# Value products in pairs, and a different order of the first two passes, in a gated cross-attention kernel

## The chip, the cores and the metric

The kernel runs on one core of one Trainium2 chip. The metric is device time in microseconds (us) of one execution; the median of three runs of the kernel before is 283.11 us (282.16 to 284.41).

## The reference

Eight batches of 256 rows of width 256 go through one gated layer: cross-attention onto a context of the same size, then a coupling network.

```python
x = x + tanh(g_xattn) * xattn(layernorm(x), ctx, ctx)   # 16 heads of 16, biases, softmax over 256 keys
x = x + tanh(g_ffn) * ffn(layernorm(x))

def xattn(query, key, value):
    q, k, v = proj(query, Wq, bq), proj(key, Wk, bk), proj(value, Wv, bv)
    p = softmax(q @ k.T / sqrt(16))
    return (p @ v) @ Wo.T + bo

def ffn(x):                                  # three cycles
    gf = global_net(x.mean(axis=1))
    for _ in range(3):
        tf = coupling_net(out)               # 256 -> 256 -> 128 -> 64 -> 1, gelu, sigmoid
        coupling = 0.1 + adaptive_range * (0.7 * gf + 0.3 * tf - 0.5) * 2
        out = out + coupling * twist(out)    # twist permutes four quarters of a row, with signs
```

## The kernel before, in words

Attention runs as a pipeline over the eight batches. Nine passes (`step`, with `st.base` from 1 to 9) follow a start that prepares batch 0 and most of batch 1. In pass s the stages work on different batches: A (batch s) transposes context and input and projects queries and keys; B (batch s-1) forms scores once to find each row's maximum, and projects values; C (batch s-2) forms scores again, with the maximum subtracted, takes exponentials and multiplies by values; D (batch s-3) normalizes, projects the output, adds the residual and takes row statistics; E (batch s-4) transposes the normalized rows for the network. A pass has eight slots (j = 0 to 7), each for one pair of head groups. A batch that doesn't exist leaves its stage out. After pass 9 a tail finishes batch 7 and runs the network for pairs of batches; the network's first products already run in passes 8 and 9.

Every engine has its own hand-written order, and semaphores tie them together.

- TensorE, in a slot: `scores` (lines 598 and 606: maxima product and exponential product, two row halves of the array side by side), then `times_values` (line 665: four products with 32 columns each, the four column strips of the array side by side; in fp32, so each is two matmuls) for the slot before, then one or more of the projections and transposes (lines 567, 561, 686, 676).
- VectorE: the maxima (line 1234), low parts of split operands (lines 1280, 1176), normalization, residual and statistics, and in pass 2 the split of the network's first weight (`split_w1`, lines 1224 and 1227).
- ScalarE: exponentials (line 1052) into `probs`, which has two buffers, and copies out of the accumulator banks.
- SP's queue issues nearly all transfers in the order written. The operands of the scores are stacked by transfers: per half of the heads three copies for queries and three for keys (line 316: two of the high part, one of the low part). `store_max` (line 352) writes the negated maxima of one half of the heads into the stacked queries; the scores of stage C wait for it at slots 0 and 4 (`max_stored`). `load` fetches input and context two batches ahead, `load_params` (lines 369 to 373) the network's weights.
- GpSimd: row scales and normalized rows; at the end of pass 1 it issues the loads of gates, in pass 2 of the network's biases.

Before pass 1, SP stacks batches 0 and 1 whole and loads batch 3; in pass 1 it then has `store_max` of batch 0, first half, and `load_params`. TensorE projects batch 1's keys ahead of pass 1.

Of the kernel before, what the change touches and what calls it, by code (L numbers as in the profile page):

```python
# [17 lines left out]
FP32 = mybir.dt.float32  # L18
# [5 lines left out]
P = 128  # L24
# [71 lines left out]
def build(nc, x, ctx_in, g_xattn, g_ffn, wq, bq, wk, bk, wv, bv, wo, bo,  # L96
          w1, b1, w2, b2, w3, b3, w4, b4, gw1, gb1, gw2, gb2, gw3, gb3, arange, out):
    with ExitStack() as stack:
# [68 lines left out]
        max_t = [sb(f"max_t{half}", [2 * HC * TC, P], F32R) for half in range(2)]  # L167
        probs = sb("probs", [P, 2, 4, S])
        o_t = sb("o_t", [P, 2, G, S])
# [123 lines left out]

        weight_bank = [pv_bank, misc[0], st_bank[0], st_bank[1]]

# [8 lines left out]
        def _(sp):  # L304
# [31 lines left out]
            def stack_keys(at, blocks):  # L336

                if at.base < RING:
                    sp.wait_ge(k_ones[at.ring], 1)
                sp.wait_ge(k_hi_done, at.count(2, 2))  # L340
                for o in blocks:
                    stack_part(at, k_st, 0, k_hi, o)
                    stack_part(at, k_st, 1, k_hi, o)
                sp.wait_ge(k_lo_done, at.count(2, 2))
                for o in blocks:
                    stack_part(at, k_st, 2, k_lo, o)
# [28 lines left out]
            load(At(2))  # L375
            for n in range(2):
                for o in range(C):
                    stack_queries(At(n), (o,))
                    stack_keys(At(n), (o,))
            load(At(3))  # L380

            def step(st):
                a, b, c = st.batch("A"), st.batch("B"), st.batch("C")
                a = a if st.base >= 2 else None
                if c:
                    store_max(c, 1)
                if a:
                    if a.base + 2 < B:
                        load(At(a.base + 2))
                    stack_queries(a, range(C))  # L390
                    stack_keys(a, range(C))
                if b:
                    store_max(b, 0)
                if st.base == 1:
                    load_params()

# [147 lines left out]
        def _(pe):  # L544
# [3 lines left out]
            def transpose_weight(i, psum):  # L548
                w = W_ORDER[i]
                pe.wait_ge(weight_in[w], 16 * C if w < 2 else 16)  # L550
                for ci in range(C):
                    for co in range(C):
                        last = nc.tensor.transpose(psum[:, ci * D + co * P:ci * D + (co + 1) * P],
                                                   w_raw[:, w, co, ci * P:(ci + 1) * P], ident[:, :])
                last.then_inc(w_tp_ready, 1)
# [54 lines left out]
            def max_bank_free(b, j, n):  # L610
# [3 lines left out]
                elif j >= 2:  # L614
                    pe.wait_ge(s1_maxed, 2 * j + n - 3)
                elif j == 1:
                    pe.wait_ge(w_t_copied, 4)
                    pe.wait_ge(w_lo_done, 2)

# [36 lines left out]
            def times_values(c, j):  # L656
# [7 lines left out]
                for i in range(4):  # L664
                    last = nc.tensor.matmul(pv_bank[SLOT * i:SLOT * (i + 1), g % 2 * S:(g % 2 + 1) * S],  # L665
                                            v_sl[:, c.u, t, 4 * g + i, :], probs[:, j % 2, 2 * (i % 2) + i // 2, :],
                                            start=(t == 0), stop=(t == TC - 1))
                last.then_inc(pv_done, 1)

            def transpose_max(st, at, half, use):  # L670
# [137 lines left out]
            def step(st):  # L808
                a, b, c, d, e = (st.batch(x) for x in STAGES)
                a = a if st.base >= 2 else None  # L810
                for j in range(8):
                    scores(b, c, j)
                    if j == 0 and d:
                        times_values(d, 7)
                    if j > 0 and c:
                        times_values(c, j - 1)
                    if j == 0:
                        if a:
                            transpose_context(st, a)
# [20 lines left out]
                    if j == 4:  # L840
                        if b:
                            transpose_max(st, b, 0, "max0")
                        if d:
                            project_y(st, d)
                    if j == 5 and b:
                        project_v(st, b, 0)
                    if j == 6:
                        if e and st.base < LAST:
                            transpose_state(st, e)
                        if b:  # L850
                            project_v(st, b, 1)
                    if st.base == B and 2 <= j < 2 + TP:
# [22 lines left out]
            project_q(Step(1), At(1))  # L875
            project_k(Step(1), At(1))

            run_steps(step)

            tail, last = Step(TAIL), At(B - 1)  # L880
            times_values(last, 7)
            transpose_outputs(tail, last, 0)
# [48 lines left out]
        def _(act):  # L931
# [77 lines left out]
            def split_q(a):  # L1009
                project_hi(a, 0, q_hi, q_ready, q_hi_done, misc[bank_of("q")])  # L1010

            def split_k(a):
                project_hi(a, 1, k_hi, k_ready, k_hi_done, misc[bank_of("k")])
# [28 lines left out]
            def step(st):  # L1042
                a, b, c, d, e = (st.batch(x) for x in STAGES)
                a = a if st.base >= 2 else None
                for j in range(8):
                    if c:
                        for i in range(2):
                            act.wait_ge(st_ready, c.count(16, 2 * j + i + 1))
                            if i == 0 and (c.base > 0 or j >= 2):
                                act.wait_ge(pv_done, c.count(8, j - 1))  # L1050
                            e_row = 1 - i
                            nc.scalar.activation(probs[:, j % 2, 2 * e_row:2 * e_row + 2, :].rearrange("p i s -> p (i s)"),  # L1052
                                                 st_bank[e_row][:, :], ACT.Exp, scale=DK ** -0.5).then_inc(exp_done, 1)
                    if j == 0:
                        if d:
                            copy_outputs(d, 1)
# [21 lines left out]
                    if j == 6 and b:  # L1078
                        copy_values(b)
                    if j == 7 and e and st.base < LAST:  # L1080
                        copy_state(e, misc[bank_of("x2_t")])
                    if st.base == B:
# [21 lines left out]
            split_q(At(0))  # L1104
            split_k(At(0))
            copy_x_t(At(1))
            copy_weight(2, weight_bank[2])
            copy_weight(3, weight_bank[3])
            copy_context(At(1))
            split_q(At(1))  # L1110
            split_k(At(1))

# [56 lines left out]
        def _(dve):  # L1169
# [14 lines left out]
            def prepare_values():  # L1184

                weight_lo(2)
                dve.wait_ge(bias_in, 16 * 6)
# [131 lines left out]
            def step(st):  # L1319
                a, b, c, d, e = (st.batch(x) for x in STAGES)  # L1320
                a = a if st.base >= 2 else None
                for j in range(8):
# [6 lines left out]
                    if j == 0 and d:  # L1329
                        norm_outputs(d, 0)  # L1330
                    if j == 0 and st.base == 1:
                        low_k(At(1))
                    if j == 1 and a:
# [8 lines left out]
                    if j == 4 and a:  # L1342
                        low_k(a)
                    if j == 5 and d:
                        residual_sum(d)
                    if j == 6 and d:
                        output_statistics(d)
                    if st.base == 1 and j == 7:
                        prepare_signs()
                    if st.base == 2:  # L1350
                        split_w1(j)
# [20 lines left out]
            input_statistics(At(2))  # L1372
            low_q(At(1))

# [121 lines left out]
```

## Time and profile before

| | us |
|---|---|
| median of three runs | 283.11 |
| profiled execution | 281.21 |
| its span, first to last instruction | 279.1 |
| TensorE busy (matmuls) | 249.7 |
| VectorE busy | 189.2 |
| ScalarE busy | 168.3 |
| GpSimd busy | 120.9 |

Busy times are sums over the span, in which stages with different limits follow each other; the passes are best read one by one. Pass 1 begins at 18.39 us of the span, pass 2 at 35.13, pass 3 at 54.91, and pass 9 ends at 204.12. "PEld" is TensorE's weight load, "clock" the share of full speed that TensorE was granted, and "issue" time in which an engine waited for nothing that the profile shows. A line of several instructions is merged: its length is from the first start to the last end.

### The profile page before, as it was taken

How to read it: one execution, taken by the hardware profiler on the slowest of the kernel's cores; microseconds unless marked ns; L12 is line 12 of the kernel's file. 1: busy time of each engine (PE TensorE's matmuls, PEld its weight loads, DVE VectorE, ACT ScalarE, POOL GpSimd, SP SyncE). 2: the span in 40 equal slices, each digit the busy share in tenths (PEclk: the TensorE clock that was granted, in tenths of full speed). 3: DMA queues.
4: the chain of work that ended last, by engine and by line, in shares of the span. 5: the costliest groups of instructions: out<-in, count | busy, mean ns of one | idle time of the engine just before them, and what ended most of it. 6: DMA issues, size and time to landing. Idle time of an engine off the chain costs nothing.

```text
span 279.1 us, 5632 instructions
## 1 busy us (share of the span) xinstructions
PE 249.7 (89%) x1934; PEld 168.7 (60%) x1934; DVE 189.2 (68%) x475; ACT 168.3 (60%) x364; POOL 120.9 (43%) x157
## 2 busy tenths in 40 slices
PE   7775499999999999999999999999799898999950
PEld 7664366667677676667667656656475565566520
DVE  5579468897997887887877883730310439897476
ACT  2450066566666766766766775586675645676691
POOL 4599307424234434433510510391291699980000
PEclk9996569999999999999999999999999999999995
DMA  5755632423224224105104100000000000000025
GB/s 161 250 200 188 160 117 99 148 80 136 99 82 150 81 80 168 62 8 174 56 7 170 61 2 5 0 4 2 0 2 0 0 0 0 4 0 1 2 101 201
DMA packets 24591, 21.36 MB, mean 77 GB/s; under 512 B 3786, under 2 KB 24522, under 8 KB 24554
## 3 DMA queue, kind: packets, MB, share of 16 engines
q1 hardware_dynamic: 23460, 20.34, 21.8%
q10 hardware_dynamic: 576, 0.52, 0.6%
q0 software_dynamic: 528, 0.14, 0.6%
q8 instruction: 16, 0.26, 0.4%
q14 instruction: 11, 0.09, 0.1%
HBM read 5.97 MB, written 2.10 MB: 29 GB/s over the span
## 4 chain that ended last, share of the span: by engine, by line
PE 77%; SPq 6%; ACT 6%; DVE 5%; issue 3%; DMA 2%; DVEq 1%; POOL 0%; ACTq 0%; POOLq 0%
PE bank L567 18%; PE bank L665 12%; PE bank L598 10%; PE bank L708 9%; PE bank L737 7%; SPq L316 5%; PE bank L561 5%; PE bank L606 5%; PE bank L728 4%; PE bank L746 2%; PE bank L686 2%; DMA q_st<-max_t 2%; PE bank L862 1%; DVE x L1415 1%; PE bank L758 1%
## 5 line engine op out<-in xcount | busy, mean ns | idle before, releaser
L1234 DVE TENSOR_REDUCE neg_max<-bank 128x2 f32<-128x512 f32 x128 | 82.1, 684 | 27.7 <-PE bank L598 27.7
L1052 ACT ACTIVATE probs<-bank 128x512 f32<-128x512 f32 x128 | 69.8, 601 | 22.0 <-PE bank L606 22.0
L598 PE MATMUL bank<-k_st,q_st 63*128 63x256 f32 x256 | 48.7, 324 | 8.7 <-DMA q_st<-max_t 3.9
L598 PEld LDWEIGHTS bank<-k_st,q_st 63*128 63x128 f32 x256 | 34.5, 197 | 24.5 <-issue 15.9
L606 PE MATMUL bank<-q_st,k_st 64*128 64x256 f32 x256 | 47.4, 314 | 1.3 <-ACT probs L1052 1.3
L665 PE MATMUL bank<-probs,v_sl 128*32 128x256 f32 x512 | 41.3, 395 | 0.0
L456 POOL TENSOR_TENSOR var_eps<-mean_var_all,eps 128x2 f32<-128x2 f32 x8 | 1.6, 194 | 82.5 <-DVE mean_var_all L1275 82.5
L606 PEld LDWEIGHTS bank<-q_st,k_st 64*128 64x128 f32 x256 | 33.3, 189 | 4.2 <-issue 2.8
L737 PE MATMUL bank<-v_sl,w_sb 128*128 128x512 f32 x48 | 23.6, 613 | 0.6 <-ACT probs L977 0.5
L502 POOL TENSOR_SCALAR xr<-x,mean_var_all,rstd_all 128x256 f32<-128x256 f32 x16 | 23.0, 1442 | 0.0
L456 POOL TENSOR_TENSOR var_eps<-mean_var,eps 128x2 f32<-128x2 f32 x8 | 1.6, 195 | 38.4 <-DVE mean_var L1258 38.3
L493 POOL TENSOR_SCALAR x2n<-x,mean_var_all,rstd_all 128x256 f32<-128x256 f32 x14 | 17.1, 1227 | 0.7
L471 POOL TENSOR_SCALAR xn<-x_in,mean_var,rstd 128x256 f32<-128x256 f32 x14 | 17.0, 1224 | 0.7
L1264 DVE SCALAR_TENSOR_TENSOR x<-bank,tanh_g,x_b 128x512 f32<-128x512 f32 x8 | 6.0, 744 | 16.8 <-PE bank L567 16.8
L507 POOL TENSOR_SCALAR tw<-xr 128x128 f32<-128x128 f32 x32 | 17.0, 554 | 0.7
L567 PE MATMUL bank<-x_t,wqo 128*128 128x256 f32 x64 | 15.8, 390 | 0.9 <-ACT x_t L1007 0.9
L970 ACT ACTIVATE v_sl<-bank,b_sb 128x512 f32<-128x512 f32 x24 | 15.2, 687 | 1.7 <-PE bank L728 1.7
L665 PEld LDWEIGHTS bank<-probs,v_sl 128*32 128x32 f32 x512 | 10.2, 108 | 9.0 <-issue 0.7
L977 ACT ACTIVATE probs<-bank,b_sb 128x512 f32<-128x512 f32 x12 | 8.2, 687 | 12.0 <-PE bank L737 11.9
L567 PE MATMUL bank<-wqo,o_nt 128*128 128x256 f32 x64 | 15.2, 381 | 0.0
L962 ACT ACTIVATE q_hi<-bank,bqk 128x256 fp32r<-128x256 f32 x16 | 6.7, 470 | 12.9 <-PE bank L567 12.9
L567 PEld LDWEIGHTS bank<-x_t,wqo 128*128 128x128 f32 x64 | 11.5, 190 | 4.8 <-issue 3.5
(190 smaller groups left out, 507.7 us busy)
## 6 DMA issues: line engine op xcount, KB each, us to landing
q_st<-q_hi SPq DMA_DIRECT2D x32, 128.0 KB, 2.1
k_st<-k_hi SPq DMA_DIRECT2D x32, 128.0 KB, 2.1
x_in<-in_x_dram SPq DMA_DIRECT2D x8, 256.0 KB, 2.8
c_in<-in_ctx_dram SPq DMA_DIRECT2D x8, 256.0 KB, 3.3
q_st<-q_lo SPq DMA_DIRECT2D x16, 128.0 KB, 2.1
k_st<-k_lo SPq DMA_DIRECT2D x16, 128.0 KB, 2.3
out_dram<-x SPq DMA_DIRECT2D x8, 256.0 KB, 2.2
q_st<-max_t SPq DMA_DIRECT2D x32, 8.0 KB
```

The lines of the kernel that those rows point to most:

```text
L471: last = nc.gpsimd.tensor_scalar(xn[:, t, :], x_in[:, a.n(), t, :], mean_var[:, t, 0:1], rstd[:, t:t + 1], ALU.subtract, ALU.mult)
L493: last = nc.gpsimd.tensor_scalar(x2n[:, t, :], x2[:, d.n(), t, :], mean_all[:, d.n(), t:t + 1], rstd_all[:, d.n(), t:t + 1], ALU.subtract, ...
L502: last = nc.gpsimd.tensor_scalar(xr[:, b, t, :], x2[:, b, t, :], mean_all[:, b, t:t + 1], rstd_all[:, b, t:t + 1], ALU.subtract, ALU.mult)
L507: last = nc.gpsimd.tensor_scalar(tw[:, b, :, to * Q:(to + 1) * Q], xr[:, b, :, of * Q:(of + 1) * Q], factor, None, ALU.mult)
L567: last = nc.tensor.matmul(psum, lhs_t, rhs, start=(i == 0), stop=(i == len(pairs) - 1))
L598: return nc.tensor.matmul(psum[:, t * S:(t + 1) * S], q_st[b.ring][rows, j, t * P:(t + 1) * P], k_st[b.ring][rows, j, :], start=True, stop ...
L606: return nc.tensor.matmul(st_bank[e][:, i * S:(i + 1) * S], k_st[c.ring][rows, 2 * g + i, t * P:(t + 1) * P], q_st[c.ring][rows, 2 * g + i ...
L665: last = nc.tensor.matmul(pv_bank[SLOT * i:SLOT * (i + 1), g % 2 * S:(g % 2 + 1) * S], v_sl[:, c.u, t, 4 * g + i, :], probs[:, j % 2, 2 * ...
L708: last = nc.tensor.matmul(uv_psum(n)[:, :], x_part[p % 2][ci][:, k // TC, k % TC * P:(k % TC + 1) * P], w_part[:, ci, :], start=(i == 0), ...
L737: last = nc.tensor.matmul(l2_bank[:, :], w2_sb[:, ci, :], h1[n % 2][:, ci, :], start=(ci == 0), stop=(ci == C - 1))
L1052: nc.scalar.activation(probs[:, j % 2, 2 * e_row:2 * e_row + 2, :].rearrange("p i s -> p (i s)"), st_bank[e_row][:, :], ACT.Exp, scale=DK ...
L1234: nc.vector.tensor_reduce(neg_max[:, j // 4, i, j % 4, :], max_psum(b, j, i)[:, :].rearrange("p (t s) -> p t s", t=TC), AX.X, ALU.max, neg ...
```

## The change

- `times_values` of two slots run one behind the other in slots 0 (last pair of the batch before), 2, 4 and 6, instead of one in each slot; `probs` gets four buffers. The output projection of stage D moves from slot 4 to 5, the residual to slot 6 and its statistics to 7; both halves of the value projection of stage B move to slot 7.
- The two copies of batch 0's high keys per half of the heads are issued by ScalarE instead of SP: the first half's behind its split of the keys, the second's behind batch 1's context copy.
- Batch 1's keys are projected in slot 0 of pass 1, behind the first scores. Batch 1's low queries, low keys and the value weight's low part are made in slots 0, 1 and 2 of pass 1.
- SP stacks batch 1 inside pass 1, half by half, and stores batch 0's first maxima between the two halves; the loads of batch 3 follow. `load_params` moves to pass 2, between the stacks of batch 2 and the store of batch 1's first maxima.
- Signs are prepared in pass 2, `split_w1` runs in pass 3. The two later weights are transposed through other banks, with waits on the first two.

```diff
-        probs = sb("probs", [P, 2, 4, S])
+        probs = sb("probs", [P, 4, 4, S])
...
-        weight_bank = [pv_bank, misc[0], st_bank[0], st_bank[1]]
+        weight_bank = [pv_bank, misc[0], pv_bank, misc[0]]
... SP: stack_keys
+                if at.base > 0:
                 sp.wait_ge(k_hi_done, at.count(2, 2))
                 for o in blocks:
                     stack_part(at, k_st, 0, k_hi, o)
                     stack_part(at, k_st, 1, k_hi, o)
... SP: order
-            for n in range(2):
-                for o in range(C):
-                    stack_queries(At(n), (o,))
-                    stack_keys(At(n), (o,))
-            load(At(3))
+            for o in range(C):
+                stack_queries(At(0), (o,))
+                stack_keys(At(0), (o,))
             def step(st):
                 if c:
                     store_max(c, 1)
+                if st.base == 1:
+                    stack_queries(At(1), (0,))
+                    stack_keys(At(1), (0,))
+                    store_max(b, 0)
+                    stack_queries(At(1), (1,))
+                    stack_keys(At(1), (1,))
+                    load(At(3))
                 if a:
                     if a.base + 2 < B:
                         load(At(a.base + 2))
                     stack_queries(a, range(C))
                     stack_keys(a, range(C))
-                if b:
+                if st.base == 2:
+                    load_params()
+                if b and st.base > 1:
                     store_max(b, 0)
-                if st.base == 1:
-                    load_params()
... TensorE: transpose_weight, values, slots
+                if i >= 2:
+                    pe.wait_ge(w_t_copied, 2)
+                    pe.wait_ge(w_lo_done, 1)
...
-                elif j == 1:
-                    pe.wait_ge(w_t_copied, 4)
-                    pe.wait_ge(w_lo_done, 2)
...
+            def times_value_pair(c, j):
+                times_values(c, j)
+                times_values(c, j + 1)
...
                     if j == 0 and d:
-                        times_values(d, 7)
-                    if j > 0 and c:
-                        times_values(c, j - 1)
+                        times_value_pair(d, 6)
+                    if j in (2, 4, 6) and c:
+                        times_value_pair(c, j - 2)
                     if j == 0:
+                        if st.base == 1:
+                            project_k(st, At(1))
...
-                        if d:
-                            project_y(st, d)
-                    if j == 5 and b:
+                    if j == 5 and d:
+                        project_y(st, d)
+                    if j == 6 and e and st.base < LAST:
+                        transpose_state(st, e)
+                    if j == 7 and b:
                         project_v(st, b, 0)
-                    if j == 6:
-                        if e and st.base < LAST:
-                            transpose_state(st, e)
-                        if b:
-                            project_v(st, b, 1)
+                        project_v(st, b, 1)
...
-            project_k(Step(1), At(1))
...
-            times_values(last, 7)
+            times_value_pair(last, 6)
... ScalarE
+            def stack_first_keys(o):
+                act.wait_ge(k_ones[0], 1)
+                act.wait_ge(k_hi_done, 2)
+                for i in range(2):
+                    act.dma_start(k_st[0][i:P:PARTS, o * HC // 2:(o + 1) * HC // 2, :].bitcast(FP32),
+                                  k_hi[:, 0, o, :].bitcast(FP32)).then_inc(stacked[0][o], 16)
...
-                            if i == 0 and (c.base > 0 or j >= 2):
-                                act.wait_ge(pv_done, c.count(8, j - 1))
+                            if i == 0 and (c.base > 0 or j >= 4):
+                                act.wait_ge(pv_done, c.count(8, j - 3))
...
             split_k(At(0))
+            stack_first_keys(0)
             copy_x_t(At(1))
+            copy_context(At(1))
+            stack_first_keys(1)
             copy_weight(2, weight_bank[2])
             copy_weight(3, weight_bank[3])
-            copy_context(At(1))
             split_q(At(1))
-            split_k(At(1))
... VectorE, slots
-                    if j == 0 and st.base == 1:
-                        low_k(At(1))
+                    if st.base == 1:
+                        if j == 0:
+                            low_q(At(1))
+                        if j == 1:
+                            low_k(At(1))
+                        if j == 2:
+                            weight_lo(2)
...
-                    if j == 5 and d:
+                    if j == 6 and d:
                         residual_sum(d)
-                    if j == 6 and d:
+                    if j == 7 and d:
                         output_statistics(d)
-                    if st.base == 1 and j == 7:
+                    if st.base == 2 and j == 7:
                         prepare_signs()
-                    if st.base == 2:
+                    if st.base == 3:
                         split_w1(j)
```

## Rows read from the trace of the kernel before

**Rows 1.** Busy time by pass: length, PE, PEld, DVE, ACT, POOL, clock, DMA share, GB/s.

```profile
18.39:35.13 16.74, 8.38 (x46) 6.09 (x46) 12.51 (x30) 1.68 (x4) 11.61 (x14) 0.64 0.59 179
35.13:54.91 19.78, 19.73 (x168) 13.00 (x168) 16.19 (x35) 12.40 (x27) 8.64 (x14) 0.88 0.39 125
54.91:75.39 20.48, 20.16 (x193) 13.73 (x192) 17.49 (x40) 13.38 (x28) 5.57 (x8) 1.00 0.32 108
116.48:137.03 20.55, 20.37 (x196) 14.12 (x196) 17.00 (x39) 14.04 (x33) 8.05 (x11) 1.00 0.24 81
157.60:180.56 22.96, 22.04 (x190) 14.53 (x191) 15.30 (x32) 14.75 (x35) 5.24 (x7) 1.00 0.01 3
180.56:204.12 23.56, 21.69 (x158) 13.28 (x158) 6.52 (x16) 16.00 (x37) 11.82 (x14) 1.00 0.01 2
```

**Rows 2.** Chain of waits at the end of pass 1: start us, us, what.

```profile
28.99 0.64 SPq L352
...
29.67 5.37 DMA q_st<-max_t
...
35.13 0.55 PE bank L598
```

**Rows 3.** Timeline of ScalarE, pass 1: start us, us, engine line operation, tiles, count.

```profile
25.90 0.25 ACT L1019 CAST max_t<-bank 32x128 fp32r<-32x128 f32 x1 [6.57 <-PE bank L676]
```

**Rows 4.** Timeline of the SP queue, passes 1 and 2.

```profile
30.27 0.40 SPq L369 DMA_DIRECT2D w_sb<-in_L_ffn_cn_w_dram  x1
...
33.14 0.47 SPq L373 DMA_DIRECT2D gw_sb<-in_L_ffn_gc_w_dram  x1
...
44.60 2.52 SPq L316 DMA_DIRECT2D q_st<-q_hi  x4
...
52.36 1.15 SPq L352 DMA_DIRECT2D q_st<-max_t  x2
```

**Rows 5.** Timeline of TensorE, second half of pass 1.

```profile
25.80 0.80 PE L598 MATMUL bank<-k_st,q_st 63*128 63x256 f32 x4
...
28.82 0.79 PE L567 MATMUL bank<-wkv_hi,ct_hi 128*128 128x256 f32 x2
...
30.40 0.79 PE L598 MATMUL bank<-k_st,q_st 63*128 63x256 f32 x4
```

**Rows 6.** Timeline of VectorE, pass 1.

```profile
18.55 0.84 DVE L1280 SCALAR_TENSOR_TENSOR q_lo<-bank,bqk,q_hi 128x256 fp32r<-128x256 f32 x2
...
21.29 3.67 DVE L1234 TENSOR_REDUCE neg_max<-bank 128x2 f32<-128x512 f32 x6
```

**Rows 7.** Timeline of TensorE, pass 2, slot 1.

```profile
38.70 1.08 PE L665 MATMUL bank<-probs,v_sl 128*32 128x256 f32 x8
```

**Rows 8.** Timeline of TensorE, pass 6, slot 1 and the pass end.

```profile
119.68 0.64 PE L665 MATMUL bank<-probs,v_sl 128*32 128x256 f32 x8
...
120.25 0.66 PE L561 MATMUL bank<-ident,xn 128*128 128x128 f32 x4
...
136.21 0.64 PE L665 MATMUL bank<-probs,v_sl 128*32 128x256 f32 x8
...
137.03 0.35 PE L598 MATMUL bank<-k_st,q_st 63*128 63x256 f32 x1 [0.18 <-issue]
```

**Rows 9.** Timelines of one value group in narrower stretches, matmuls and weight loads.

```profile
119.92 0.40 PE L665 MATMUL bank<-probs,v_sl 128*32 128x256 f32 x4
...
119.67 0.15 PEld L665 LDWEIGHTS bank<-probs,v_sl 128*32 128x32 f32 x7
```

**Rows 10.** Instructions of lines 1224 and 1227: duration ns min/median/max, first and last start.

```profile
L1224 DVE TENSOR_SCALAR uv_hi<-w_sb,ones x2: 344/350/356, 37.7 to 40.2; 128x256 fp32r<-128x256 f32 x2
...
L1227 DVE SCALAR_TENSOR_TENSOR uv_lo<-w_sb,ones,uv_hi x2: 475/476/476, 49.0 to 50.6; 128x256 fp32r<-128x256 f32 x2
```

**Rows 11.** Timeline of TensorE, pass 9, slot 6.

```profile
198.20 0.50 PE L606 MATMUL bank<-q_st,k_st 64*128 64x256 f32 x4 [0.76 <-ACT probs L1052]
...
199.94 0.73 PE L708 MATMUL bank<-uv_hi,q_hi 128*128 128x512 f32 x2 [0.67 <-DVE q_lo L1298]
```

More of the change, by code:

```diff
@@ L339, in stack_keys @@
                     sp.wait_ge(k_ones[at.ring], 1)
[L340 to L343, printed above, removed]
+                if at.base > 0:
+                    sp.wait_ge(k_hi_done, at.count(2, 2))
+                    for o in blocks:
+                        stack_part(at, k_st, 0, k_hi, o)
+                        stack_part(at, k_st, 1, k_hi, o)
                 sp.wait_ge(k_lo_done, at.count(2, 2))
@@ L665, in times_values @@
                     last = nc.tensor.matmul(pv_bank[SLOT * i:SLOT * (i + 1), g % 2 * S:(g % 2 + 1) * S],
-                                            v_sl[:, c.u, t, 4 * g + i, :], probs[:, j % 2, 2 * (i % 2) + i // 2, :],
+                                            v_sl[:, c.u, t, 4 * g + i, :], probs[:, j % 4, 2 * (i % 2) + i // 2, :],
                                             start=(t == 0), stop=(t == TC - 1))
                 last.then_inc(pv_done, 1)
+            def times_value_pair(c, j):
+                times_values(c, j)
+                times_values(c, j + 1)
             def transpose_max(st, at, half, use):
@@ L1048, in step @@
                             act.wait_ge(st_ready, c.count(16, 2 * j + i + 1))
-                            if i == 0 and (c.base > 0 or j >= 2):
-                                act.wait_ge(pv_done, c.count(8, j - 1))
+                            if i == 0 and (c.base > 0 or j >= 4):
+                                act.wait_ge(pv_done, c.count(8, j - 3))
                             e_row = 1 - i
-                            nc.scalar.activation(probs[:, j % 2, 2 * e_row:2 * e_row + 2, :].rearrange("p i s -> p (i s)"),
+                            nc.scalar.activation(probs[:, j % 4, 2 * e_row:2 * e_row + 2, :].rearrange("p i s -> p (i s)"),
                                                  st_bank[e_row][:, :], ACT.Exp, scale=DK ** -0.5).then_inc(exp_done, 1)
                     if j == 0:
+                        if st.base == 1:
+                            split_k(At(1))
                         if d:
@@ L1077, in step @@
                             copy_max(b, 0, "max0")
[L1078 to L1081, printed above, removed]
+                    if j == 7:
+                        if e and st.base < LAST:
+                            copy_state(e, misc[bank_of("x2_t")])
+                        if b:
+                            copy_values(b)
                     if st.base == B:
@@ L1184, in prepare_values @@
             def prepare_values():
-                weight_lo(2)
                 dve.wait_ge(bias_in, 16 * 6)
@@ L1330, in step @@
                         norm_outputs(d, 0)
-                    if j == 0 and st.base == 1:
-                        low_k(At(1))
+                    if st.base == 1:
+                        if j == 0:
[4 more added lines that the diff above has]
+                            weight_lo(2)
                     if j == 1 and a:
@@ L1372, in _ @@
             input_statistics(At(2))
-            low_q(At(1))
             run_steps(step)
```

## Prediction

> **What bounds the kernel now.** I first read the busy time by pass [rows 1]. The kernel walks the batches in nine passes; a full one takes 20.48 to 20.55 us, of which TensorE is busy 20.16 to 20.37: it is the bound there, at the full clock (1.00). VectorE has 17.0 to 17.5 us of work in the same time, so a faster TensorE has about 3 us before VectorE takes over. The first pass is another matter: 16.74 us with TensorE busy 8.38, a clock of 0.64 and DMA at a share of 0.59. The chain of waits says what ends it [rows 2]: the store of batch 0's first maxima is issued by the SP queue at 28.99, its second half lands 5.37 us after its issue, and only then (35.13) does pass 2 start. The maxima themselves were copied out by 26.15 [rows 3]: the store sat 2.8 us behind stack copies, at 2.52/4 = 0.63 us each, and behind the loads of batch 3 [rows 4].
>
> **First pass.** ScalarE takes four of SP's stack copies (two per half of the heads). At 0.63 each SP gets 2.5 us back, and ScalarE pays 2.5, half of it ahead of batch 1's x copy. Behind these issues on ScalarE stand batch 1's x and context copies, two weight copies and its query split; VectorE takes up the last only after its first maxima, so they cost no more than the x copy's 0.5 below. Moving batch 1's key projection behind the first scores takes 1.6 us of TensorE out of the way (one row of value blocks, six matmuls, takes 28.82 to 30.40 = 1.58 at half clock [rows 5]; the keys' twelve at full clock the same). Scores can therefore start at 18.39 - 1.6 + 0.5 (the later x copy) = 17.3. From there VectorE sets the pace, from about 18.0: eight pairs of maxima at 3.67/3 = 1.22 each, and now between them the low parts of queries and keys (0.84 each), a weight's low part and the split (0.6 each, as one reduction) [rows 6]: 9.8 + 2.9 = 12.7, so maxima end near 30.7; four pairs and all four others are done at 25.8, so batch 0's first half is copied near 26.5, hardly later than before. What changes is the store: SP is done with six copies of batch 1 by then and issues it at once, ahead of the other six and of the loads, which are needed only later. At 2 to 3 us to land it is there by 30. Next late is TensorE: the last scores need the banks of the sixth pair (28.2), and both value projections now follow them (28.8), 2 x 1.58 at half clock, so pass 2 starts near 32.0 (30.6 if the clock were up). Against 35.13 that is 3.1 us.
>
> **Second pass, and what takes it back.** The parameters' five loads move from the end of SP's first pass to the second, ahead of the store of batch 1's first maxima, which TensorE needs at the head of pass 3. Before, SP's queue from the first query copy to that store ran without a gap: 44.60 to 52.36, 7.76 us, and the store had landed by 54.91 at the latest (2.55) [rows 4, 1]; pass 3 started exactly then. So SP was already just in time. Now 30.27 to 33.61 = 3.34 us of loads come between (2.5 if all five go at the 0.4 to 0.47 of the rows shown). Query copies began 9.47 us into pass 2. A value group leaves slot 1 (1.0 at half clock, 1.08 busy [rows 7]), and part of the slow clock goes, so I take 8.2: 32.0 + 8.2 + 7.76 = 48.0 for the end of the stacks, 50.5 to 51.3 for the store, 53.0 to 53.9 for its landing. TensorE would be ready near 50 (19.78 less 1.0 for the value group, which the pass gets rid of to the next one, less some 0.7 of slow clock). It waits about 3.4 us, pass 3 starts near 53.4 instead of 54.91, and of 3.1 us won 1.5 remain. After a wait like this the clock can fall: it averaged 0.64 over the first pass with its gaps, and at 38.70, in slot 1 of pass 2, a value group still took 1.08 against 0.64 [rows 7, 8]. If it falls for as long, 35.13 to about 39.7, half of 4.6 us is lost; if it holds, nothing: 0 to 2.3 us. I take 1.0, since VectorE's own work covers a part of it.
>
> **Value products in pairs.** A group of four products runs as two sets of four concurrent matmuls. They start at 119.68 and 119.92, and the next operation at 120.25 [rows 8, 9]: 0.24 per set, then 0.33, so 0.09 is what the change of shape costs. A pair is four sets, 4 x 0.24 + 0.09 = 1.05 instead of 2 x 0.57 = 1.14: 0.09 won. Nothing else streams less. A second gain is at the pass end: slot 7 holds only scores and values, 136.21 to 137.03 = 0.82 instead of 0.57, since the next scores wait for the exponentials and maxima of slot 7, and the next group starts 0.16 later as well. Putting both value projections there covers it: 0.4. Output projection, state transpose and residual move by a slot without a new wait that I can find (the odd slots keep 1.7 us, over the two exponentials' 1.2). A full pass: 4 x 0.09 + 0.4 = 0.75. The bounds of a pair are 0.33 (drain and last set both hidden) and -0.06 (below). Passes 5 to 7: 3 x 0.75 = 2.2.
>
> **Passes 3 and 4.** The split of w1 moves from pass 2, which has no outputs to normalize, into pass 3: 4 x 0.34 + 4 x 0.475 = 3.3 us [rows 10] on a VectorE with 17.5: 20.8 against TensorE's 19.75. That debt is paid in passes 3 and 4 and takes about 1.4 us of the 2 x 0.75 that the two would win. Together 0.1.
>
> **Passes 8 and 9.** Pass 8 has the pairs and the same slot 7: 0.8. In pass 9 TensorE waits 0.76 for exponentials and 0.67 for a low part [rows 11]; the output projection, moved one slot on, falls into these. The pairs lengthen ScalarE's way to the second low part by about 0.2: net 1.2. The residual of batch 6 now comes behind that low part, 1.2 us later; its normalized rows are needed some 2 us after the pass ends and still meet that.
>
> **Sum** against the profiled execution (281.21; span 279.1 and 2.1 around it): -1.5 + 1.0 - 0.1 - 2.2 - 0.8 - 1.2 = -4.8. This execution is 1.9 below the median of 283.11, to which I apply the same difference: **278.3 us**.
>
> **Rivals.**
> - *The second pass gives back little.* TensorE's clock is up by 29, pass 2 starts at 30.6, the parameters are issued in 2.5 us: pass 3 starts near 51, 4 us early, the wait is under 2 us and the clock holds. -4.0 - 4.3 = -8.3: 274.8. For it: the bound of 2.55 for a landing is one from above. Against: scores at 30.40 still took 0.79, as at 25.80, after work with few gaps between [rows 5].
> - *Weight loads do not hide in a pair.* If the second group's eight loads (0.15 us [rows 9]) have to wait until the first group's matmuls end, each of the 32 pairs loses 0.06 instead of winning 0.09. 32 x 0.15 = 4.8 worse: 283.1, no change. Against: the loads of a group's second set are done while its first set is in flight, seven in 0.15 us. The Trainium skill, TensorE: Matmul & The Clock Gate, section Part 3 (The mechanism), says that a weight load overlaps matmuls in flight only where it goes to other row groups; these tiles differ in columns alone. By that rule no second set could load early; this trace shows it doing so, which leaves the rival a small chance.
> - *The parameters' landing holds the store: slower.* Place: head of pass 3. If the store, behind 0.56 MB on the same queue, needs 5.37 us after its second issue as it did behind two loads, it lands at 51.2 + 0.6 + 5.4 = 57.2, 2.3 later than before, with the whole 2.3 of slow clock behind it: +4.6 - 4.3 = +0.3, 283.4; with a longer hold, slower one for one. It decides from a landing at about 56.9 on. For it: the same five loads with the same queue. Against: behind stack copies alone a store landed in 2.55 at most, and GpSimd's gate broadcasts, which the code puts at the end of pass 1, are not there a second time.
>
> **Chances.** Forecast 0.50 (276 to 280.5: the store's landing, clock and pair bounds), small give-back 0.20, unhidden loads 0.13, slower 0.12, something unseen 0.05 (half of it slow). About 1% (2.8 us) is what a measurement of this kernel tells from no change. Faster by over 1% (below 280.3): 0.46 + 0.20 = 0.66. Within 1%: 0.04 + 0.13 + 0.07 + 0.02 = 0.26. Slower: 0.05 + 0.03 = 0.08. The range takes in the first two cases and the better half of the third: 273.5 to 282. The forecast alone: 276 to 280.5.
>
> **What will show it.** Start of pass 2 near 32, released by a projection and not by a store; SP's parameter loads between key copies and store, and pass 3's first scores waiting some 3 us for that store; clock in the slices after it. Sets of a pair 0.24 apart, next operation 0.33 behind the last. Full passes near 19.8, pass 3 and 4 over 20, pass 9 near 22.4. A pass 3 that starts with no wait, full passes below 19.5 or still at 20.5 would each prove a step wrong.

## The result and the profile after

The changed kernel takes 278.17 us (median of 4 runs, 277.63 to 278.66) against 283.76 for the kernel before beside it (282.16 to 285.75), with a measured ratio of 0.986, 95% interval 0.982 to 0.991, faster by 1.4%. The forecast was 278.3. The plain quotient of the two medians is 0.980; the ratio of 0.986 belongs to about 282.0 for the kernel before, which is what three later comparisons gave it (medians of 281.68, 282.00 and 282.13). So 278.17 is 3.5 to 5.6 us below the kernel before, depending on which of its medians is taken.

The two profiled executions are closer: 281.21 and 278.66, 2.55 apart, the one below every run of its kernel in this comparison, the other the slowest of its four. Against this pair the forecast's sum of -4.8 is 2.2 too large, and most of what follows is about where these 2.2 went.

Busy time by pass of the changed kernel, columns as in [rows 1] (a clock of 1.00 is 2.4 GHz, 0.50 is 1.2). Line numbers in rows are each kernel's own.

```profile
17.34:32.34 15.00, 9.85 (x58) 7.56 (x58) 13.82 (x31) 2.14 (x6) 12.49 (x16) 0.71 0.33 104
32.34:53.43 21.09, 17.18 (x160) 12.24 (x159) 15.08 (x35) 13.02 (x28) 10.06 (x16) 0.96 0.57 185
53.43:76.27 22.84, 21.12 (x191) 15.07 (x192) 18.99 (x47) 13.63 (x28) 3.79 (x6) 0.93 0.29 96
76.27:96.10 19.83, 19.83 (x196) 14.52 (x196) 16.42 (x40) 13.60 (x31) 7.83 (x9) 1.00 0.32 110
96.10:116.49 20.39, 19.90 (x196) 14.53 (x195) 16.93 (x42) 14.76 (x35) 8.25 (x11) 1.00 0.32 107
116.49:136.80 20.31, 19.89 (x195) 14.54 (x196) 16.41 (x38) 14.22 (x33) 8.01 (x10) 1.00 0.24 82
136.80:156.62 19.82, 19.82 (x194) 14.50 (x194) 15.11 (x31) 13.79 (x32) 4.57 (x6) 1.00 0.25 83
156.62:179.17 22.55, 21.78 (x191) 14.96 (x190) 15.35 (x32) 14.86 (x34) 4.72 (x6) 1.00 0.01 3
179.17:201.11 21.94, 21.31 (x158) 13.50 (x158) 6.00 (x17) 16.27 (x35) 11.48 (x15) 1.00 0.01 2
```

Passes 4 and 7 take 19.83 and 19.82, all of it TensorE: the full pass as forecast (19.8). Passes 5 and 6 have the same TensorE work (19.90, 19.89) and are half a microsecond longer; pass 3 is three longer. Against the kernel before, pass 2 starts 2.79 earlier, pass 3 1.48 earlier, pass 4 0.88 *later*, pass 8 0.98 earlier, and pass 9 ends 3.01 earlier.

The chain of waits around the start of pass 3 (start us, us, what; line 576 is projections, 607 scores, 671 value products):

```profile
47.93 2.47 PE bank L576 x16
50.40 3.03 issue
53.43 0.35 PE bank L607
...
54.16 1.67 PE bank L671 x16
```

And the SP queue in the second pass (lines 370 to 374 are the parameters, 353 the store of maxima; the last row merges the two issues of this store, the second of which starts at 51.6, with those of a later one):

```profile
47.04 1.25 SPq L316 DMA_DIRECT2D k_st<-k_lo  x2
48.33 0.59 SPq L370 DMA_DIRECT2D w_sb<-in_L_ffn_cn_w_dram  x1
...
50.50 0.47 SPq L374 DMA_DIRECT2D gw_sb<-in_L_ffn_gc_w_dram  x1
51.01 8.26 SPq L353 DMA_DIRECT2D q_st<-max_t  x4
```

TensorE is ready at 50.40 and idles 3.03 us for a store that SP could have issued at 48.33. The wait is shown as "issue", for nothing else of the profile ends in it; that it is the store is settled by the first experiment. Behind it the pair of value products takes 1.67 instead of 1.00. At the start of pass 4 the same queue is late once more, with no parameters ahead of the store:

```profile
71.24 0.60 SPq L316
71.84 0.04 issue
71.89 1.91 SPq L316
73.80 0.04 issue
73.85 0.57 SPq L353
74.41 0.04 issue
74.46 1.72 DMA q_st<-max_t
76.18 0.09 issue
76.27 0.35 PE bank L607
```

One stack copy takes 1.91 instead of 0.60 us, the store comes that much later, and TensorE waits 1.72 us for the store's landing. Passes 6 and 7 begin with shorter waits, shown as "issue" again, behind two copies that take 2.40 and 2.31 instead of 1.25 us (SP queue, then TensorE's timeline):

```profile
107.75 2.40 SPq L316 DMA_DIRECT2D q_st<-q_lo  x2
...
132.00 2.31 SPq L316 DMA_DIRECT2D k_st<-k_lo  x2
```

```profile
116.49 0.35 PE L607 MATMUL bank<-k_st,q_st 63*128 63x256 f32 x1 [0.49 <-issue]
...
136.80 0.35 PE L607 MATMUL bank<-k_st,q_st 63*128 63x256 f32 x1 [0.42 <-issue]
```

### The profile page after: what moved, and what is told of

Same layout as the page of the kernel before. It is cut to its first block, busy times and chain, and to the rows that moved or that the text cites. A ratio compares the mean times of both kernels' runs of the same rounds, so it can differ in the third digit from the quotient of the medians.

```text
span 276.5 us, 5632 instructions
## 1 busy us (share of the span) xinstructions
PE 246.0 (89%) x1934; PEld 172.1 (62%) x1934; DVE 187.2 (68%) x475; ACT 169.5 (61%) x364; POOL 120.6 (44%) x157
## 3 DMA queue, kind: packets, MB, share of 16 engines
q1 hardware_dynamic: 22884, 19.82, 21.6%
## 4 chain that ended last, share of the span: by engine, by line
PE 73%; DVE 10%; ACT 5%; issue 4%; SPq 3%; DVEq 1%; POOL 1%; DMA 1%; ACTq 1%; POOLq 0%
PE bank L576 17%; PE bank L671 10%; PE bank L719 9%; PE bank L607 9%; PE bank L748 7%; PE bank L570 5%; PE bank L615 4%; DVE neg_max L1255 4%; PE bank L739 4%; SPq L316 3%; PE bank L697 2%; PE bank L757 2%; PE bank L873 1%; DVE x L1440 1%; PE bank L769 1%
## 5 line engine op out<-in xcount | busy, mean ns | idle before, releaser
L615 PE MATMUL bank<-q_st,k_st 64*128 64x256 f32 x256 | 46.6, 311 | 0.0
L671 PE MATMUL bank<-probs,v_sl 128*32 128x256 f32 x512 | 34.9, 391 | 0.0
L615 PEld LDWEIGHTS bank<-q_st,k_st 64*128 64x128 f32 x256 | 32.7, 187 | 2.5 <-issue 2.4
L508 POOL TENSOR_SCALAR xr<-x,mean_var_all,rstd_all 128x256 f32<-128x256 f32 x16 | 22.0, 1380 | 0.0
L671 PEld LDWEIGHTS bank<-probs,v_sl 128*32 128x32 f32 x512 | 13.5, 110 | 10.2 <-ACT probs L1070 0.4
L576 PE MATMUL bank<-wqo,o_nt 128*128 128x256 f32 x64 | 15.9, 390 | 0.0
L748 PEld LDWEIGHTS bank<-v_sl,w_sb 128*128 128x128 f32 x48 | 8.1, 189 | 9.7 <-issue 6.7
```

Of the source, the lines that this page charges most:

```text
L508: last = nc.gpsimd.tensor_scalar(xr[:, b, t, :], x2[:, b, t, :], mean_all[:, b, t:t + 1], rstd_all[:, b, t:t + 1], ALU.subtract, ALU.mult)
L576: last = nc.tensor.matmul(psum, lhs_t, rhs, start=(i == 0), stop=(i == len(pairs) - 1))
L615: return nc.tensor.matmul(st_bank[e][:, i * S:(i + 1) * S], k_st[c.ring][rows, 2 * g + i, t * P:(t + 1) * P], q_st[c.ring][rows, 2 * g + i ...
L748: last = nc.tensor.matmul(l2_bank[:, :], w2_sb[:, ci, :], h1[n % 2][:, ci, :], start=(ci == 0), stop=(ci == C - 1))
```

## The experiments

**The store ahead of the parameters.** In the changed kernel only the order of two issues in SP's second pass:

```diff
-                if st.base == 2:
-                    load_params()
                 if b and st.base > 1:
                     store_max(b, 0)
+                if st.base == 2:
+                    load_params()
```

> The changed kernel with one thing moved: in the second pass the SP queue issues the parameters' five loads behind the store of batch 1's first maxima instead of ahead of it. Theory (the loads cost SP 2.64 us of issue ahead of the store, and the wait of 3.03 us at the head of pass 3 is that and the store's landing): the store is issued near 48.4, pass 3 starts near 50.8 instead of 53.43, the clock does not fall behind it, and pass 3 itself loses the 1.1 us in which value products took 1.74 instead of 1.07. Part of this goes into VectorE's 19 us of work in pass 3; I expect pass 4 to start 2.5 to 3.5 us earlier and the time to be 274.5 to 276 against 278.2. Rival (VectorE's split of w1 bounds pass 3, the wait at its head is cover for it): pass 3 starts early but is as much longer, 277.5 to 278.5. Rival (the landing, not the issue, is late): the wait stays above 2 us and the time stays.

Measured: 273.81 us, ratio to the kernel before 0.972 (0.966 to 0.977). Passes 2 and 3 by busy time, and TensorE's row at the start of pass 3:

```profile
32.42:50.51 18.09, 16.95 (x161) 11.96 (x160) 13.88 (x32) 12.92 (x28) 8.66 (x14) 0.99 0.53 171
50.51:70.80 20.29, 19.52 (x191) 14.14 (x192) 19.18 (x45) 13.64 (x28) 4.81 (x6) 1.00 0.42 136
```

```profile
50.51 0.35 PE L607 MATMUL bank<-k_st,q_st 63*128 63x256 f32 x1 [0.38 <-issue]
```

The wait falls from 3.03 to 0.38, the clock in pass 3 is 1.00, and pass 4 starts at 70.80 instead of 76.27: 5.5 us, more than the 2.5 to 3.5 expected, and 4.4 in the medians (4.2 by the two ratios). About 1.0 of the 5.5 is not this edit's: the wait at pass 4 is 0.74 here instead of 1.72, as the slow copy ahead of it is less slow. Order of issue, not the landing, was late; and VectorE's 19.18 us fit into the pass, so both rivals fall.

**The store from another queue.** ScalarE issues the first-maxima stores of batches 1 to 7, and SP does not:

```diff
-                if b and st.base > 1:
-                    store_max(b, 0)
...
+                    if j == 5 and b and st.base > 1:
+                        store_first_max(b)
```

> The changed kernel with the store of each batch's first maxima (batches 1 to 7) issued by ScalarE in slot 5, behind that slot's exponentials, instead of by SP at the end of its pass. Theory (the SP queue's stack copies are just in time since the pairs made the passes shorter, and the store is the last in that queue): the waits at the starts of pass 3 (3.03), pass 4 (1.72), pass 6 (0.49) and pass 7 (0.42) shrink; the second halves of the stacks become the next thing due, so a full pass with a late stack copy may keep a part. Passes 4 to 7 near 19.85 each; time 271.5 to 274.5. ScalarE pays two issues of about 0.6 us in a pass in which it has 3 us to spare. Rival (the waits at the pass starts are for exponentials or maxima and only look like the store): no change, 277.5 to 279. Rival (the issues on ScalarE delay the exponentials and TensorE waits in the middle of the pass): full passes 20.5 or longer, 279 or more.

Measured: 272.47 us, ratio 0.968 (0.963 to 0.973), as the first theory had it. Passes 3 to 6 by busy time:

```profile
51.06:71.01 19.95, 19.61 (x192) 14.16 (x192) 18.95 (x44) 13.31 (x28) 4.81 (x6) 1.00 0.42 135
71.01:91.15 20.14, 20.14 (x196) 14.66 (x196) 17.68 (x46) 14.01 (x32) 8.24 (x10) 1.00 0.32 108
91.15:110.99 19.84, 19.84 (x197) 14.53 (x196) 16.48 (x39) 14.21 (x33) 8.08 (x10) 1.00 0.34 110
110.99:130.83 19.84, 19.84 (x197) 14.52 (x196) 16.47 (x39) 14.21 (x33) 8.08 (x10) 1.00 0.25 83
```

No pass waits for a store any more. In this execution, too, single stack copies of passes 5 and 6 are slow (2.17 and 1.96 us for two instead of 1.25), and they cost nothing, for nothing urgent stands behind them. The one wait left at a pass start is 0.25 us for a low part of the keys, at pass 4. The store's place in SP's queue is what the changed kernel loses, at pass 3 and after. Of the 5.7 us between the medians the one moved line of the first experiment has 4.4; the other 1.3 are not clear of the scatter of the two kernels' runs (272.34 to 274.17 and 272.08 to 273.04), and what is said of the passes after it rests on the waits that are gone.

**The two halves of the change alone.** First the kernel before with the pairs and their slots only:

```diff
-                    if j > 0 and c:
-                        times_values(c, j - 1)
+                    if j in (2, 4, 6) and c:
+                        times_value_pair(c, j - 2)
...
+                    if j == 7 and b:
+                        project_v(st, b, 0)
+                        project_v(st, b, 1)
```

> The kernel before with the value products in pairs and the moves of slots that go with them, nothing of the first and second pass. Forecast's theory (pairs and the filled slot 7 are worth 0.75 us in each full pass and 0.8 and 1.2 in passes 8 and 9): full passes 19.8, the time 283.8 - 6 = 277.5 to 278.5. Theory after the result (SP's queue gives a part back wherever a copy in it is late): passes 19.8 only where no stack copy of that pass is over 2 us, 20.3 elsewhere; pass 9 shorter by 1.6; 279 to 281. Rival (pairs win nothing, the gain was all of the front): 283 to 284.

Then the changed kernel with that taken out again, so that first pass, parameters and w1 alone are moved.

> The changed kernel without the pairs and without the moves of slots that go with them: key copies by ScalarE, key projection and store in the new order, parameters and the split of w1 one pass later. Forecast's theory: pass 3 starts 1.5 us earlier, 1.0 goes into the slow clock and about 1.4 into VectorE's work in passes 3 and 4: no gain, 283 to 284.5 against 283.8. Rival (the front's gain survives and the pairs brought only the rest): 280 to 282. Rival (alone it is a loss, as pass 3's wait and low clock cost more than the 1.5): 284.5 to 286.

Measured: pairs alone 279.38 us, 0.993 (0.990 to 0.996), within 279 to 281, with passes 3 to 7 of 19.83 to 20.22; front alone 284.80, 1.010 (1.006 to 1.014), a loss, as its last rival had it. Multiplied they give 1.003, and the whole change has 0.986: each half needs the other. With pairs alone, pass 2 takes 22.13 us instead of 19.78: the split of w1 is still in it, and from 47 to 51 VectorE is busy throughout while TensorE has 2.63 of 4.00 us and waits for maxima (busy time of that stretch, and TensorE's row):

```profile
47.00:51.00 4.00, 2.63 (x33) 1.42 (x29) 4.00 (x9) 2.88 (x7) 4.00 (x8) 1.00 0.54 175
```

```profile
49.90 0.38 PE L598 MATMUL bank<-k_st,q_st 63*128 63x256 f32 x1 [1.27 <-DVE neg_max L1238]
```

TensorE idles 1.37 us in that pass, against 0.05 before. The rest of the 2.35 is clock: 0.78 over the pass instead of 0.88, and 0.70 from 51.0 to its end, behind that wait.

With the front alone, the value projections stand in slots 5 and 6 of the first pass, and TensorE reaches the end early and waits for the last maxima. The second pass begins at 33.50 at the half clock (granted clock 0.50 until 39.12) and takes 22.94 us. Its last 2.67 are once more the wait behind the parameters, and the clock falls after that too (0.63 from 56.44 to 61.00). TensorE's rows at the starts of passes 2 and 3:

```profile
33.50 0.55 PE L607 MATMUL bank<-k_st,q_st 63*128 63x256 f32 x1 [1.47 <-DVE neg_max L1251]
...
56.44 0.55 PE L607 MATMUL bank<-k_st,q_st 63*128 63x256 f32 x1 [2.67 <-issue]
```

In the whole change the two projections in slot 7 lie in just the first of these gaps, and pass 2 begins at 32.34.

**Pairs without slots, slots without pairs**, both on the kernel in which ScalarE stores. The first puts single groups back, with two buffers of `probs`, and leaves slot 7 filled; the second keeps pairs and puts the other operations back.

> The kernel in which ScalarE issues the store of the first maxima (272.47 us, full passes 19.84), with the value products one group per slot again and everything else, the filled slot 7 too, left as it is. Forecast's size (a pair wins 0.09, four pairs a pass): full passes 20.20, the time 2.5 to 3 us longer. Reading of the trace after (a pair wins 0.13): full passes 20.36, 3.5 to 4 us longer. Rival (pairs win nothing, all of the 0.70 per pass is slot 7): full passes 19.85, same time.

> The kernel in which ScalarE issues the store of the first maxima, pairs kept, but value projections back in slots 5 and 6, output projection in 4, residual and statistics in 5 and 6, as before. Forecast's size (the empty slot 7 costs 0.4): full passes 20.25. Remainder of the trace (0.70 less 4 x 0.13): 20.02 to 20.05. In both the first pass ends with TensorE waiting some 1.5 us for the last maxima, as in the kernel with the front alone, and the second pass starts at the half clock, 1.5 to 2.5 us more. Together 274.5 to 277. Rival (slot 7 costs nothing beside pairs, and the first pass has time to spare): 272.5 to 273.5.

Measured: 278.26 (0.986) and 281.18 (0.998) against 272.47. Both are misses: every reading expected a part of the gain to stay with one of the halves. Pairs alone also lose at the end of the first pass, as expected: TensorE waits 1.47 us for the last maxima, and pass 2 has a clock of 0.85. A full pass with slots alone, with pairs alone, and of the kernel with the front alone, which has neither (there SP still issues the store):

```profile
114.18:134.92 20.74, 20.69 (x195) 14.20 (x194) 16.86 (x40) 14.07 (x32) 8.05 (x10) 1.00 0.24 80
```

```profile
113.92:134.62 20.70, 19.95 (x196) 14.63 (x195) 16.61 (x39) 14.18 (x32) 8.05 (x10) 1.00 0.24 83
```

```profile
119.82:140.37 20.55, 20.37 (x194) 14.12 (x195) 16.71 (x39) 14.05 (x33) 8.09 (x11) 1.00 0.24 81
```

Neither 20.55, slots alone 20.74, pairs alone 20.70, both 19.84. The columns tell why. With pairs alone TensorE's work falls to 19.95, but slot 7, which has no value group now, is only scores, and the next scores wait for its maxima (TensorE's timeline):

```profile
115.41 0.35 PE L605 MATMUL bank<-k_st,q_st 63*128 63x256 f32 x1 [0.75 <-DVE neg_max L1263]
```

With slots alone that wait is gone, none for a buffer of `probs` shows in a full pass, and TensorE's work grows to 20.69: some operations that stood next to others now stand alone between scores. The transposed maxima in slot 4, for one, hold the next scores back by 0.34 us there, and 0.13 go by to the output projection behind them in the kernel with neither (two rows of TensorE's timeline of each):

```profile
126.46 0.28 PE L680 MATMUL bank<-ident,max_parts 128*32 128x128 f32 x1
126.80 0.35 PE L605 MATMUL bank<-k_st,q_st 63*128 63x256 f32 x1
```

```profile
132.26 0.28 PE L682 MATMUL bank<-ident,max_parts 128*32 128x128 f32 x1
132.39 1.89 PE L576 MATMUL bank<-wqo,o_nt 128*128 128x256 f32 x8
```

That is 0.21 of the 0.32 by which the work grew over the kernel with neither; the rest was not taken apart.

**The three edits of the first pass**, each undone on the kernel in which ScalarE stores (272.47): batch 0's key copies back on SP; batch 1's keys projected ahead of the pass; batch 0's store behind all copies and loads.

> The kernel in which ScalarE issues the store of the first maxima, with batch 0's first key copies back on the SP queue (four copies of 0.6 us). Theory (SP's queue stands on the way to the first scores and to the store of the first pass): first scores 0.6 to 1.2 us later, pass 2 starts 1 to 2 us later, 273.5 to 274.5. Rival (VectorE's maxima set the first pass, and ScalarE's issues cost its copies as much as they save SP): within 0.5 us, 272 to 273.

> The kernel in which ScalarE issues the store of the first maxima, with batch 1's keys projected and split ahead of the first pass again. Forecast's theory (the twelve matmuls stand ahead of the first scores: 1.6 us): scores start 1.3 to 1.6 us later, and since VectorE's maxima then run without a gap the second pass starts 1 to 1.6 us later: 273.5 to 274.2. Rival (the first scores wait for stack copies, not for TensorE, and the projection hides in that wait): 272 to 273.

> The kernel in which ScalarE issues the later stores of first maxima (272.47 us), with batch 0's store, which SP issues in the first pass, put back behind all twelve stack copies of batch 1 and the loads of batch 3. Theory (undoing ScalarE's key copies cost nothing and undoing the key projection 0.8, so the place of this store is what won the first pass): the store is issued 4 to 5 us later (six copies at 0.6, two loads at 0.5), near 32, lands at 34.5 to 37, the second pass starts 2 to 4 us later with a fallen clock behind it: 275 to 277.5. Rival (the first pass is bound by VectorE's maxima and the projections behind them, and the store has 3 us to spare): 272.3 to 273.3.

Measured: 272.66, 273.24 and 275.56 us. ScalarE's key copies are worth 0.2 us, which these runs do not tell from nothing; the key projection 0.8 (0.6 against the 272.66 measured beside it), less than the 1 to 1.6 expected: with it ahead, scores start at 19.25 instead of 18.02 and pass 2 at 33.52 instead of 33.09. The place of the store is worth 3.1. For the last, SP's row of the store, TensorE's row at the start of pass 2, and the clock behind it:

```profile
29.33 7.93 SPq L353 DMA_DIRECT2D q_st<-max_t  x4
```

```profile
33.95 0.35 PE L605 MATMUL bank<-k_st,q_st 63*128 63x256 f32 x1 [1.60 <-issue]
```

```profile
33.95:35.50 1.55, 1.55 (x15) 1.20 (x17) 1.04 (x2) 1.01 (x3) 0.00 (x0) 1.00 0.00 0
35.50:39.00 3.50, 3.50 (x24) 2.45 (x26) 2.83 (x5) 2.92 (x8) 0.00 (x0) 0.51 0.14 44
33.95:54.49 20.54, 19.76 (x158) 13.48 (x158) 13.72 (x31) 12.55 (x27) 8.67 (x14) 0.83 0.35 114
```

Only 0.9 to 1.5 us of the loss is a later start (33.95 against 33.09 in the kernel in which ScalarE stores, 32.49 in the next experiment's run, which is alike up to there); pass 2 takes 20.54 us instead of 17.97 and 18.67, much of it at half the clock. The store is issued at 29.33 and not near 32 as expected, 1.7 us later than with ScalarE's stores (27.63). Its second half follows at 30.0 and the scores begin at 33.95: if they wait for it, as the theory has it, it lands about 4 us after its issue behind the two loads, as it landed after 5.37 behind them in the kernel before [rows 2]. No run moved the loads alone.

**The split of w1 over two passes**, on the same kernel:

```diff
-                    if st.base == 3:
-                        split_w1(j)
+                    if st.base in (3, 4) and j % 2:
+                        split_w1(4 * (st.base - 3) + j // 2)
```

> The kernel in which ScalarE issues the store of the first maxima, with the eight pieces of w1's split spread over passes 3 and 4 (four each, in the odd slots) instead of all in pass 3. Forecast's theory (3.3 us more in pass 3 put VectorE over TensorE and cost 1.4 us in passes 3 and 4): 0.7 to 1.4 us less, 271 to 271.8. Reading of the traces since (with no wait at its head pass 3 takes 19.95, TensorE busy 19.61 and VectorE 18.95: the split fits): no change, 272.2 to 272.8.

Measured: 272.13 us, 0.966 (0.961 to 0.971): 0.3 less, between the two expectations and within what the runs scatter. Pass 3 is 19.57 instead of 19.95 and pass 4 19.85 instead of 20.14, 0.7 together, of which pass 2, 18.67 instead of 17.97 at a lower clock in this execution, hides a part or all. So the split's place costs 0.7 us at most. This is the shortest time of all runs, not told apart from 272.47 and 272.66; all three beat both kernels.

## Why the prediction was right, and where it was not

**First pass: right in its sum, wrong in its shares.** Scores start at 17.34 (17.3 forecast), pass 2 at 32.34 (32.0), released by the value projections at half clock. But the 2.5 us that ScalarE takes off SP were not what mattered, nor much of the 1.6 of the key projection; the store's place is, as the prediction also said. SP has time to spare ahead of that store (its queue in the changed kernel):

```profile
22.54 0.53 SPq L316 DMA_DIRECT2D k_st<-k_lo  x1
26.88 1.24 SPq L353 DMA_DIRECT2D q_st<-max_t  x2
```

It sits idle for 3.8 us until the maxima are copied, so 2.5 us less to issue bring the store no earlier.

**Second pass: right.** Wait 3.03 (3.4), start of pass 3 53.43 (53.4), TensorE ready at 50.40 (50). The loads took 2.64 us to issue, not the 3.34 of the sum. The rival in which little is given back had a pass 2 from 30.6 and a clock that holds, and neither came; its time, 274.8, is nearly reached by the kernel with the store ahead, 273.81, in another way: the price of that order was 4.4 us, and one moved line recovers it.

**The clock at pass 3** was mis-sized. From the first scores of the pass to those of slot 1 it takes 53.43 to 57.85 = 4.42 us; the same stretch of pass 5, with no wait ahead, takes 96.09 to 98.90 = 2.81. That is 1.6 lost, at a granted clock of 0.61, where 1.0 was taken from a range of 0 to 2.3.

**VectorE's debt from w1's split, 1.4 us: wrong.** With no late store passes 3 and 4 take 19.95 and 20.14 us, and spreading the split makes them 0.7 shorter at most. In the changed kernel nothing of the debt is left: pass 3 without its wait (1.72) and the clock's 1.6 is 19.5, pass 4 is 19.83. The step added 3.3 us to VectorE's 17.5 [rows 1, 10]; the pass has 18.95. Durations in the rows overlap: in VectorE's timeline of the kernel in which ScalarE stores, a high part is followed by the next operation after 0.26 us (54.63 to 54.89), a low part after 0.39 (64.81 to 65.20), 2.6 us for the eight, and the last low part runs in pass 4. The rest of the difference was not looked into.

**SP's queue in passes 3 to 7: the missed step.** "SP was already just in time" was written of pass 2 and not carried on. In the four passes of the changed kernel whose successor waits, the scores begin 2.41 to 2.44 us after the store's first issue; after passes 4 and 7 they begin 3.01 and 3.02 after it and wait for nothing. So the slack there is 0.6. In the kernel before it was 0.1 in pass 2 (52.36 to 54.91) and 1.5 in passes 4 and 6 (92.03 to 95.93, 133.11 to 137.03). Copies slow by 1.2 in its pass 5 left 0.3 and cost nothing. Shorter passes take most of this slack, and then a slow copy ends in a wait: 1.72, 0.49 and 0.42 us, 2.6 together. Passes 5 to 7 gained 1.14 instead of 2.2 (before: 61.66 from 95.94 to 157.60; after: 60.52), and passes 3 and 4 together lost 1.6 where -0.1 and the clock's 1.0 were forecast. The tally: -4.8 in the sum, 2.6 for these waits, -1.4 for the debt that was not there, 0.6 more for the clock, 0.4 for pass 8 below, makes -2.6; the two executions are 2.55 apart. Two misses of opposite sign partly cancel in it, which is luck.

**Pairs and slot 7: right in their total, 0.71 against 0.75, wrong as a sum of two.** In the trace after, the operation behind a pair starts 1.01 us after it (117.15 to 118.16) instead of 2 x 0.57, so a pair gives 0.13, not 0.09. But the two gains cannot be had one by one: each alone makes the pass 0.15 to 0.19 longer, and both together 0.71 shorter.

**Pass 8** gave 0.41 instead of 0.8; why was not looked into. **Pass 9** gave 1.62, and 0.46 of it went back behind its end, where by the code a pair leaves one group more to the tail: 1.16 net, against 1.2.

**The rivals.** Weight loads do hide: the sixteen matmuls of a pair, with sixteen loads that all go to the same rows, take 1.01 us to the next operation, where two groups took 1.14 and the rival asked for 1.20. The Trainium skill, TensorE: Matmul & The Clock Gate, section Part 3 (The mechanism), lets a load overlap matmuls in flight only where the row groups differ, and in another sentence of the section also where it goes to the background weight buffer. By the first sentence a pair would have lost 0.06; the measurement decides against it, and does not contradict the second. The slower case had the store land 5.4 us after its second issue, behind the parameters; that issue came at 51.6 and the scores began at 53.43, so it landed within 1.9. At pass 4, where no parameters stand ahead, an 8 KB half of the store landed 1.72 after its issue. The Trainium skill, DMA: Bandwidth & Descriptors, section Anatomy of one DMA, puts the fixed part of a transfer issued from GpSimd at about 2.0 us; this one, of 8 KB and issued by SP, comes to a little less.

**The median.** The profiled executions differ by 2.55, and the forecast's scale put -4.8 on a median of 283.11. That it met 278.17 so closely owes something to scatter: the kernel before had medians from 281.68 to 283.76, and by the ratio of 0.986 the change is worth 3.9 us of 283.11, not 4.8.

## What to carry to other kernels

A queue seen to be just in time at one place may have little slack in the other passes too, and whoever shortens the passes has to work it out anew for each; put what is waited for ahead of what is not, or on another queue. Two gains in the same stretch are to be priced together, since one may uncover the wait that the other covers. A sum that comes out right has to be taken apart all the same: here an error of 1.4 us on VectorE hid half of one of 2.6 on a queue.

## What was not expected of the hardware

- Equal stack copies of 128 KB take 0.60 to 0.63 us to issue; now and then one takes far longer (1.91 us at 71.89 in the changed kernel; 2.17 and 1.96 for two where ScalarE stores; 3.77 for four in pass 5 of the kernel before). What makes them slow stays open.
- In the run with batch 0's store last, the clock falls some time after the wait and not in it: behind the wait of 1.60 it is 1.00 for 1.55 us and then 0.51. The length of the wait does not decide alone: behind 1.72 at pass 4 of the changed kernel it stayed at 1.00 for the whole pass, and with pairs alone it fell behind 1.27.
